# A selective scan with its products in the SBUF slot of the state instead of two PSUM banks

## The chip, the cores and the metric

One Trainium2 chip, one of its cores. The metric is the device time of one execution in microseconds (us), the median of the runs.

## The reference, cut to what matters

The input is x with 2 x 2048 rows of 128 features. A Mamba layer (256 inner channels, 16 states per channel, 4 convolution taps) is followed by a layer of 8 experts, of which each row takes one. The change lies in the selective scan of the Mamba layer:

```
delta = softplus(dt @ dt_proj_w + dt_proj_b)
A = -exp(A_log)
dA  = exp(delta[..., None] * A)                       # per channel d and state n
dBu = delta[..., None] * Bm[:, :, None, :] * u[..., None]
h   = dA_t * h + dBu_t                                # along the time t
y   = einsum('bdn,bn->bd', h, C_t)                    # summed over the 16 states
y   = (y + u * D) * silu(z);  out = y @ out_proj_w;  residual + out
```

## The kernel before, in words

Everything is float32. The 4096 rows are worked through in 8 chunks of 512 time steps (`CHUNKS`, C = 512). The channels lie across partitions and time along the columns. 256 channels x 16 states are 32 tiles of 128 partitions x 512 columns (K = 32 per chunk): a partition holds one of 32 channels (DG) for one of four states (S), so a group of four tiles (J = 4) covers 32 channels with all 16 states, and there are G = 8 groups in a chunk, 64 in all.

Engines run programs of their own, written out by hand, each in its own order; semaphores join them. `walk` runs the body for chunk 0, in a loop for chunks 1 to 5, and for chunks 6 and 7. For each tile k of a chunk:

- ScalarE (`exp_tile`, L608) makes da = exp(a_rep * delta_rep) into a ring of 8 SBUF slots (`DA_RING`), waiting on scan_done for the slot.
- TensorE (`spread_w`, L749) spreads w = delta * u of a group's channels over the partitions into one of two PSUM banks, w_ps.
- VectorE (`mul`, L437) multiplies w_ps, in PSUM, by the replicated B, bc_rep, in SBUF. The product dbu goes to one of two PSUM banks, dbu0 and dbu1, by the parity of k.
- VectorE (`scan`, L449) runs the recurrence along time: h = da * h + dbu, starting from a carry column, into a ring of 16 SBUF slots (`H_RING`). Its streams are da (SBUF) and dbu (PSUM).
- GpSimd (POOL), once a group of four tiles is scanned: it copies the four end states to carry (L354) and multiplies the four h tiles in place by the replicated C (L362), 2048 columns in one instruction, both sources in SBUF.
- TensorE (`sum_states`, L767) sums the states of two groups, eight tiles, into y_ps, and counts nsum_done; so a pair of groups gives back eight slots of h.

VectorE's order is two products, two scans, and so on (`body`); in between, twice a chunk, `gate` (L425) multiplies y_ps by silu(z): for the half before at k = 10, for the current one at k = 26. A product waits for w_ps (wrep_ready), for bc_rep at k = 0, and on scan_done for the dbu bank, that is for the scan two tiles before. A scan waits for da (exp_done), for its product (mul_done), at every eighth k on nsum_done for the slot of h, and at the start of a group on carry_saved.

POOL also does four steps of the softplus of the next chunk, in groups 2 to 5, one ahead of the copy and multiply of its group (`softplus_step`, L334, L338, L341 and L345, each 1024 columns, SBUF only). SP's queue carries the DMAs that replicate B, C and delta across partitions; its transfers for chunk f + 1 wait on mul_done and hc_done of the chunk before and on exp_done.

Before the loop, TensorE writes 16 small matmuls for the replicated A into dbu0 and VectorE copies them out to a_rep (L472). After the loop comes the expert layer, with routing on VectorE, POOL and TensorE, and 39 tiles of rows gathered and scattered by POOL's indirect DMAs. Of it the text below uses, on VectorE, L1183 (scans over 32 columns, two SBUF sources), L1185 and L1211 (two SBUF sources), L1193 (one SBUF source) and L1215 (one SBUF source and a scalar per partition); on POOL, L1092 (a power of 16 columns) and L1094 (a product of 1248 columns), both out of SBUF.

Of the kernel before, what the change touches and what calls it, by code (L numbers as in the profile page):

```python
# [13 lines left out]
def mamba_layer(nc, x, in_proj_w, conv_w, conv_b, x_proj_w, dt_proj_w, dt_proj_b, A_log, D, out_proj_w,  # L14
# [6 lines left out]
    DIN, N = A_log.shape  # L21
# [9 lines left out]
    S, DG = 4, 32  # L31
    Q = P // DG
    G = HALVES * Q
    J = N // S
    K = G * J
    DA_RING, H_RING = 8, 16
# [5 lines left out]
    with ExitStack() as ctx:  # L42
        def sb(name, shape):
            return ctx.enter_context(nc.sbuf_tensor(name, shape, F32))

        def bank(name):
            return ctx.enter_context(nc.psum_tensor(name, [P, C], F32))

        def sem(name):
            return ctx.enter_context(nc.semaphore(name))  # L50
# [9 lines left out]
        a_neg = sb("a_neg", [P, HALVES, N])  # L60
# [7 lines left out]
        spread = sb("spread", [P, Q, P])  # L68
# [29 lines left out]
        da = sb("da", [P, DA_RING, C])  # L98
        h = sb("h", [P, H_RING, C])
# [3 lines left out]
        small_in = base[0:W1.shape[0], 0:3, :]  # L103

        w_ps = [bank("w_ps0"), bank("w_ps1")]
        dbu = [bank("dbu0"), bank("dbu1")]
        y_ps = [bank("y_ps0"), bank("y_ps1")]
        pa = [bank("pa0"), bank("pa1")]

# [58 lines left out]
        scan_done = sem("scan_done")  # L168
        carry_saved = sem("carry_saved")
        hc_done = sem("hc_done")  # L170
        nsum_done = sem("nsum_done")
# [35 lines left out]
        def at(i, n):  # L207
            return bass.ds(i, n)

        def slot(f):  # L210

            return f + f // SEQ_CHUNKS
# [153 lines left out]
        def _(dve):  # L366
            v = nc.vector
# [61 lines left out]
            def mul(f, k):  # L429
                gr, j = divmod(k, J)  # L430
                if j == 0:
                    dve.wait_ge(wrep_ready, G * f + gr + 1)
                if k == 0:
                    dve.wait_ge(bcrep_landed, 64 * f + 64)
                if not isinstance(f, int) or K * f + k >= 2:
                    dve.wait_ge(scan_done, K * f + k - 1)
                v.tensor_tensor(dbu[k % 2][:, :], w_ps[gr % 2][:, :],  # L437
                                bc_rep[:, at(f % 2, 1), j, :].rearrange("p o t -> p (o t)"),
                                ALU.mult).then_inc(mul_done, 1)

            def scan(f, k):
                gr, j = divmod(k, J)
                dve.wait_ge(exp_done, K * f + k + 1)
                dve.wait_ge(mul_done, K * f + k + 1)
                if k % 8 == 0 and (not isinstance(f, int) or 4 * f + k // 8 >= 2):
                    dve.wait_ge(nsum_done, 4 * f + k // 8 - 1)
                if j == 0 and (not isinstance(f, int) or f >= 1):
                    dve.wait_ge(carry_saved, K * f - K + J * gr + J)
                v.tensor_tensor_scan(h[:, k % H_RING, :], da[:, k % DA_RING, :], dbu[k % 2][:, :],  # L449
                                     carry[:, at(slot(f), 1), k], ALU.mult, ALU.add).then_inc(scan_done, 1)  # L450

            inner_variances(1, EARLY, BLOCKS)
# [15 lines left out]
            dve.wait_ge(arep_mm, 1)  # L468
            for gr in range(G):
                for st in range(S):  # L470
                    src = dbu[0][DG * st:DG * st + DG, N * gr:N * gr + N].rearrange("p (j s) -> p j s", s=S)
                    last = v.tensor_copy(a_rep[DG * st:DG * st + DG, gr, :], src[:, :, st])  # L472
            last.then_inc(arep_ready, 1)
            dve.wait_ge(arep_ready, 1)
# [1 line left out]
            def body(f, first, second, finish):  # L476
                for k in range(0, K, 2):
                    if finish and k == 10:
                        gate(f - 1, 1)
                    if k == 26:  # L480
                        gate(f, 0)
                    mul(f, k)
                    mul(f, k + 1)
                    scan(f, k)
                    scan(f, k + 1)
# [3 lines left out]
            for i in range(SCORED):  # L489
                last = v.bn_stats(stats[:, i, :], x_all[:, i, :])  # L490
# [200 lines left out]
        def _(pe):  # L691
            t = nc.tensor
# [96 lines left out]
            project_z(0, y_ps)  # L789
            pe.wait_ge(aneg_ready, 2)  # L790
            for gr in range(G):
                last = t.matmul(dbu[0][:, N * gr:N * gr + N], spread[:, gr % Q, :], a_neg[:, gr // Q, :], start=True, stop=True)
            last.then_inc(arep_mm, 1)
            project_u(1, 0)
            project_u(1, 1)
# [3 lines left out]
            for i in range(3):  # L799
                last = t.transpose(y_ps[0][:, E * i:E * i + E], small_in[:, i, :], ident[0:E, 0:E])  # L800
# [605 lines left out]
def program(nc, mamba_inputs, ffn_inputs, out):  # L1406
    x = mamba_inputs[0]
    T, DM = x.shape[0] * x.shape[1], x.shape[2]
    EXT = DM + 5
    bc_scratch = nc.dram_tensor("bc_scratch", (32, 512), F32, kind="Internal").ap()  # L1410
    x_rows = nc.dram_tensor("x_rows", (T, EXT), F32, kind="Internal").ap()
    E, F, D = ffn_inputs[3].shape
    w1_turned = nc.dram_tensor("w1_turned", (D, E, F), F32, kind="Internal").ap()
    w2_turned = nc.dram_tensor("w2_turned", (D, E, F), F32, kind="Internal").ap()
    blocks = T // P
    scored = blocks - 2 * (512 // P)
    centroids, gamma, beta, W1, b1, W2, b2 = ffn_inputs
    with ExitStack() as ctx:
        x_ext = ctx.enter_context(nc.sbuf_tensor("x_ext", [P, blocks, EXT], F32))
        small_t = ctx.enter_context(nc.sbuf_tensor("small_t", [P, 3, E], F32))  # L1420
        score = ctx.enter_context(nc.sbuf_tensor("score", [P, blocks, E], F32))
        x1_mv = ctx.enter_context(nc.sbuf_tensor("x1_mv", [P, blocks, 2], F32))
        mamba_layer(nc, *mamba_inputs, W1, W2, w1_turned, w2_turned, bc_scratch, x_ext[:, :, 0:DM],
                    (centroids, gamma, beta), small_t, score, x1_mv)
        expert_layer(nc, x_ext, small_t, score, x1_mv, scored, W1, b1, W2, b2, w1_turned, w2_turned, x_rows, out)
# [26 lines left out]
```

## Time and profile before

| | us |
|---|---|
| median of 3 runs | 676.22 |
| lowest and highest run | 675.74 and 676.23 |
| the profiled execution | 677.56 |
| its span in the trace | 675.8 |

The profiled execution has a time of its own, 677.56 us, and the trace covers a span of 675.8 us of it; the rest lies around the span. PE is TensorE's matmul, PEld its weight load, DVE VectorE, ACT ScalarE, POOL GpSimd, SP the engine that issues most DMAs. In a group of instructions, "out<-in" names the tiles, then come partitions x columns and the count; "busy" is the time in which at least one of the group ran, then the mean duration of one, and the idle time of the engine just before them with what ended it. Instructions of one engine can overlap a little, so the busy time can be less than count times mean.

### The profile page before, as it was taken

Reading aid. Unit: us, or ns where it says so; the run is one execution under the profiler, and the core shown is the slowest. Engines: PE = TensorE matmul, PEld = TensorE weight load, DVE = VectorE, ACT = ScalarE, POOL = GpSimd, SP = SyncE. Lnnn points to the kernel's source line nnn. Section 1 sums busy time; section 2 is a strip of 40 time slices with the busy share of each in tenths; the row PEclk is TensorE's granted clock in tenths of the full one; section 3 lists DMA queues with packets and bytes.
Section 4 is the critical chain, followed back from the end, with each engine's and each line's share of the span. In section 5 each row is a group of like instructions: output and inputs, shape, how many; then the busy total and the mean of one; then the engine's idle time right before and its main releaser. Section 6 shows DMA issues by size and latency. Waiting matters only on the chain. (4 is left out here: it accounts for less than half of the span.)

```text
span 675.8 us, 8904 instructions
## 1 busy us (share of the span) xinstructions
PE 486.8 (72%) x1999; PEld 234.6 (35%) x1999; DVE 573.2 (85%) x976; ACT 384.9 (57%) x660; POOL 477.3 (71%) x282
## 2 busy tenths in 40 slices
PE   0896668877886986787698674777884614978883
PEld 0342212222331322233133221323441413977773
DVE  2469999999999999999999999999997592755553
ACT  1578955774785667577567656644551102656552
POOL 5504797698679769858967975996665444777774
PEclk9997879887987988799798786977897855999998
DMA  7074625404603531450362147147102497878760
GB/s 183 4 160 93 125 65 106 85 20 104 128 0 78 110 65 31 97 124 0 89 120 44 42 104 203 29 96 206 74 0 124 144 245 272 323 282 296 260 229 17
DMA packets 45965, 80.69 MB, mean 119 GB/s; under 512 B 9006, under 2 KB 18546, under 8 KB 45681
## 3 DMA queue, kind: packets, MB, share of 16 engines
q1 hardware_dynamic: 41408, 74.67, 41.0%
q0 software_dynamic: 2496, 4.76, 2.8%
q10 hardware_dynamic: 2032, 0.95, 0.7%
q8 instruction: 9, 0.15, 0.1%
q14 instruction: 20, 0.16, 0.1%
HBM read 31.46 MB, written 9.45 MB: 61 GB/s over the span
## 5 line engine op out<-in xcount | busy, mean ns | idle before, releaser
L449 DVE TENSOR_TENSOR_SCAN h<-da,carry,dbu 128x512 f32<-128x512 f32 x256 | 313.8, 1268 | 1.6 <-ACT da L608 1.6
L362 POOL TENSOR_TENSOR h<-h,bc_rep 128x2048 f32<-128x2048 f32 x64 | 289.9, 4529 | 12.6 <-POOL carry L354 12.6
L608 ACT ACTIVATE da<-delta_rep,a_rep 128x512 f32<-128x512 f32 x256 | 173.1, 716 | 98.2 <-DVE h L449 97.5
L437 DVE TENSOR_TENSOR dbu<-w_ps,bc_rep 128x512 f32<-128x512 f32 x256 | 163.5, 687 | 0.0
L767 PE MATMUL y_ps<-h,gather 128*32 128x512 f32 x512 | 137.8, 688 | 25.5 <-POOL h L362 25.5
L749 PE MATMUL w_ps<-w,spread 128*128 (+1 forms) x128 | 82.2, 728 | 71.4 <-DVE dbu L437 70.5
L767 PEld LDWEIGHTS y_ps<-h,gather 128*32 128x32 f32 x512 | 30.4, 125 | 138.7 <-issue 94.2
L354 POOL COPY carry<-h 128x4 f32 (+1 forms) x64 | 12.1, 189 | 83.0 <-DVE h L449 83.0
L712 PE MATMUL pa<-xn_t,w_tap 128*128 (+1 forms) x128 | 59.6, 612 | 1.6 <-ACT xn_t L531 1.0
L749 PEld LDWEIGHTS w_ps<-w,spread 128*128 128x128 f32 x128 | 22.8, 212 | 109.0 <-issue 69.5
L1103 POOL DMA_INDIRECT rows<-x_rows,id_in x39 | 38.2, 978 | 21.3 <-issue 10.7
L1114 POOL DMA_INDIRECT out<-done_rows,id_out x39 | 39.6, 1015 | 17.7 <-issue 10.0
L1380 PE MATMUL f_bank<-xhat_t,now 128*128 128x128 f32 x312 | 45.0, 290 | 1.3 <-ACT xhat_t L1297 1.3
L1241 DVE TENSOR_SCALAR xhat<-rows 128x128 f32<-128x128 f32 x39 | 14.2, 365 | 36.9 <-DMA rows<-x_rows,id_in 36.9
L1297 ACT ACTIVATE xhat_t<-f_bank,now 128x128 f32<-128x128 f32 x39 | 17.9, 458 | 45.8 <-PE f_bank L1369 45.1
L1391 PE MATMUL f_bank<-now,hidden_t 128*128 128x128 f32 x312 | 42.4, 280 | 0.0
L1380 PEld LDWEIGHTS f_bank<-xhat_t,now 128*128 128x128 f32 x312 | 40.2, 201 | 2.0 <-issue 1.9
L1391 PEld LDWEIGHTS f_bank<-now,hidden_t 128*128 128x128 f32 x312 | 38.7, 195 | 0.2
L1313 ACT ACTIVATE hidden_t<-f_bank,now 128x128 f32<-128x128 f32 x78 | 24.4, 364 | 21.2 <-PE f_bank L1380 21.2
L712 PEld LDWEIGHTS pa<-xn_t,w_tap 128*128 128x128 f32 x128 | 24.2, 194 | 34.8 <-issue 33.5
L334 POOL TENSOR_TENSOR delta<-e,delta 128x1024 f32<-128x1024 f32 x7 | 16.5, 2361 | 27.3 <-ACT delta L585 27.3
L1250 DVE TENSOR_SCALAR hidden_t<-f_bank,now 128x128 f32<-128x128 f32 x78 | 23.7, 345 | 6.6 <-PE f_bank L1380 6.3
(188 smaller groups left out, 614.5 us busy)
## 6 DMA issues: line engine op xcount, KB each, us to landing
now<-record SPq DMA_DIRECT2D x39, 579.0 KB, 3.8
bc_rep<-bc_scratch SPq DMA_DIRECT2D x32, 512.0 KB, 10.1
delta_rep<-delta SPq DMA_DIRECT2D x256, 64.0 KB, 2.0
record<-w_turned SPq DMA_DIRECT2D x2, 2048.0 KB, 11.0
x_rows<-x_ext SPq DMA_DIRECT2D x4, 532.0 KB, 8.5
x_ext<-in_L_attn_x SPq DMA_DIRECT2D x4, 512.0 KB, 9.8
xn_t<-in_L_ffn_W SPq DMA_DIRECT2D x1, 2048.0 KB, 9.5
w_turned<-xn_t SPq DMA_DIRECT2D x1, 2048.0 KB, 14.4
```

What stands on the lines that cost most here:

```text
L362: g.tensor_tensor(hk, hk, c_rep, ALU.mult).then_inc(hc_done, J)
L437: v.tensor_tensor(dbu[k % 2][:, :], w_ps[gr % 2][:, :], bc_rep[:, at(f % 2, 1), j, :].rearrange("p o t -> p (o t)"), ALU.mult).then_inc(mu ...
L449: v.tensor_tensor_scan(h[:, k % H_RING, :], da[:, k % DA_RING, :], dbu[k % 2][:, :], carry[:, at(slot(f), 1), k], ALU.mult, ALU.add).then_ ...
L608: a.activation(da[:, k % DA_RING, :], delta_rep[:, gr, :], ACT.Exp, scale=a_rep[:, gr, j:j + 1]).then_inc(exp_done, 1)
L712: last = t.matmul(pa[half][:, :], w_tap[:, k, P * half:P * half + P], xn_t[:, xn_cols(n, k)], start=(k == 0), stop=(k == TAPS - 1))
L749: t.matmul(w_ps[gr % 2][:, :], spread[:, q, :], w[:, at(f % 2, 1), half, :].rearrange("p o t -> p (o t)"), start=True, stop=True).then_inc ...
L767: last = t.matmul(y_ps[half][DG * q:DG * q + DG, :], gather[:, :], h[:, k % H_RING, :], start=False, stop=(j == J - 1))
L1103: g.indirect_dma_start(out=rows[:, u, :], out_offset=None, in_=x_rows, in_offset=IndexOn(id_in[:, i:i + 1], 0)).then_inc(rows_in[u], 16)
L1114: g.indirect_dma_start(out=out, out_offset=IndexOn(id_out[:, i:i + 1], 0), in_=done_rows[:, i % RING, :], in_offset=None, bounds_check=T - ...
L1313: last = a.activation(hidden_t[:, u % 2, P * c:P * c + P], bk[2 + u % 2][:, P * c:P * c + P], ACT.Relu, bias=now[:, u, B1_AT + c:B1_AT + c ...
L1380: last = t.matmul(bk[2 + 2 * half + u % 2][:, P * c:P * c + P], now[:, u, W1_AT + f0:W1_AT + f0 + P], xhat_t[:, u % 2, :], start=True, sto ...
L1391: last = t.matmul(bk[6 + u % 2][:, 0:D], hidden_t[:, u % 2, P * c:P * c + P], now[:, u, W2_AT + D * c:W2_AT + D * c + D], start=(c == 0), ...
```

## The change

The product is written to the slot of h that its scan will fill, `h[:, k % H_RING, :]` in SBUF, and the scan reads its second stream there and overwrites it in place. The two banks dbu0 and dbu1 are gone; one bank, a_ps, is left for the replicated A ahead of the loop. The product no longer waits on scan_done. As it is now the first to write the slot, the wait on nsum_done at every eighth k stands in front of the product and no longer in front of the scan.

```diff
         w_ps = [bank("w_ps0"), bank("w_ps1")]
-        dbu = [bank("dbu0"), bank("dbu1")]
+        a_ps = bank("a_ps")
         y_ps = [bank("y_ps0"), bank("y_ps1")]
...
                 if k == 0:
                     dve.wait_ge(bcrep_landed, 64 * f + 64)
-                if not isinstance(f, int) or K * f + k >= 2:
-                    dve.wait_ge(scan_done, K * f + k - 1)
-                v.tensor_tensor(dbu[k % 2][:, :], w_ps[gr % 2][:, :],
+                if k % 8 == 0 and (not isinstance(f, int) or 4 * f + k // 8 >= 2):
+                    dve.wait_ge(nsum_done, 4 * f + k // 8 - 1)
+                v.tensor_tensor(h[:, k % H_RING, :], w_ps[gr % 2][:, :],
                                 bc_rep[:, at(f % 2, 1), j, :].rearrange("p o t -> p (o t)"),
                                 ALU.mult).then_inc(mul_done, 1)
...
                 dve.wait_ge(exp_done, K * f + k + 1)
                 dve.wait_ge(mul_done, K * f + k + 1)
-                if k % 8 == 0 and (not isinstance(f, int) or 4 * f + k // 8 >= 2):
-                    dve.wait_ge(nsum_done, 4 * f + k // 8 - 1)
                 if j == 0 and (not isinstance(f, int) or f >= 1):
                     dve.wait_ge(carry_saved, K * f - K + J * gr + J)
-                v.tensor_tensor_scan(h[:, k % H_RING, :], da[:, k % DA_RING, :], dbu[k % 2][:, :],
+                v.tensor_tensor_scan(h[:, k % H_RING, :], da[:, k % DA_RING, :], h[:, k % H_RING, :],
                                      carry[:, at(slot(f), 1), k], ALU.mult, ALU.add).then_inc(scan_done, 1)
...
-                    src = dbu[0][DG * st:DG * st + DG, N * gr:N * gr + N].rearrange("p (j s) -> p j s", s=S)
+                    src = a_ps[DG * st:DG * st + DG, N * gr:N * gr + N].rearrange("p (j s) -> p j s", s=S)
...
-                last = t.matmul(dbu[0][:, N * gr:N * gr + N], spread[:, gr % Q, :], a_neg[:, gr // Q, :], start=True, stop=True)
+                last = t.matmul(a_ps[:, N * gr:N * gr + N], spread[:, gr % Q, :], a_neg[:, gr // Q, :], start=True, stop=True)
```

## Rows read from the trace of the kernel before

**Rows 1.** The page: busy time of each engine, its share of the span, instructions.

```profile
PE 486.8 (72%) x1999; PEld 234.6 (35%) x1999; DVE 573.2 (85%) x976; ACT 384.9 (57%) x660; POOL 477.3 (71%) x282
```

**Rows 2.** Busy time by stage, the chunk loop: stretch and length, then each engine.

```profile
50.00:515.00 465.00, 354.24 (x1153) 129.70 (x1152) 463.33 (x530) 301.38 (x461) 360.28 (x155) 0.87 0.37 84
```

**Rows 3.** Groups of instructions by line: busy us, mean ns, idle before.

```profile
L449 DVE TENSOR_TENSOR_SCAN h<-da,carry,dbu 128x512 f32<-128x512 f32 x256 | 313.8, 1268 | 1.6 <-ACT da L608 1.6
L362 POOL TENSOR_TENSOR h<-h,bc_rep 128x2048 f32<-128x2048 f32 x64 | 289.9, 4529 | 12.6 <-POOL carry L354 12.6
...
L437 DVE TENSOR_TENSOR dbu<-w_ps,bc_rep 128x512 f32<-128x512 f32 x256 | 163.5, 687 | 0.0
...
L334 POOL TENSOR_TENSOR delta<-e,delta 128x1024 f32<-128x1024 f32 x7 | 16.5, 2361 | 27.3 <-ACT delta L585 27.3
...
L354 POOL COPY carry<-h 128x4 f32 (+1 forms) x64 | 12.1, 189 | 83.0 <-DVE h L449 83.0
...
L425 DVE TENSOR_TENSOR yg<-y_ps,zg 128x512 f32<-128x512 f32 x16 | 10.8, 672 | 6.4 <-PE y_ps L767 6.4
```

**Rows 4.** Timeline of one group on VectorE and POOL: start us, us, what.

```profile
57.39 1.27 DVE L437 TENSOR_TENSOR dbu<-w_ps,bc_rep 128x512 f32<-128x512 f32 x2
...
57.63 0.19 POOL L354 COPY carry<-h 128x4 f32<-128x4 f32 x1 [25.63 <-DVE h L449]
...
58.05 4.52 POOL L362 TENSOR_TENSOR h<-h,bc_rep 128x2048 f32<-128x2048 f32 x1 [0.23 <-POOL carry L354]
...
58.57 2.44 DVE L449 TENSOR_TENSOR_SCAN h<-da,carry,dbu 128x512 f32<-128x512 f32 x2
...
62.11 2.44 DVE L449 TENSOR_TENSOR_SCAN h<-da,carry,dbu 128x512 f32<-128x512 f32 x2
...
64.47 1.27 DVE L437 TENSOR_TENSOR dbu<-w_ps,bc_rep 128x512 f32<-128x512 f32 x2
```

**Rows 5.** Instructions of one line: duration ns min/median/max, first and last start.

```profile
L449 DVE TENSOR_TENSOR_SCAN h<-da,carry,dbu x256: 1250/1269/1290, 51.5 to 513.5; 128x512 f32<-128x512 f32 x128
...
L362 POOL TENSOR_TENSOR h<-h,bc_rep x64: 4507/4528/4549, 58.1 to 515.3; 128x2048 f32<-128x2048 f32 x64
...
L1183 DVE TENSOR_TENSOR_SCAN upto<-ones,block_count x8: 199/202/225, 542.3 to 543.2; 128x32 f32<-128x32 f32 x8
```

**Rows 6.** Timeline after the loop: VectorE with SBUF sources, and POOL.

```profile
540.33 5.79 POOL L1092 TENSOR_TENSOR f_rstd<-f_var,f_half 128x16 f32<-128x16 f32 x2 [1.16 <-DVE f_var L1177]
...
542.33 1.04 DVE L1183 TENSOR_TENSOR_SCAN upto<-ones,block_count 128x32 f32<-128x32 f32 x8
543.40 0.42 DVE L1185 TENSOR_TENSOR more<-upto,rows_of 128x256 f32<-128x256 f32 x1
...
544.93 0.18 DVE L1193 TENSOR_SCALAR neg_exp<-neg_exp 128x32 f32<-128x32 f32 x1
...
548.52 1.45 DVE L1211 TENSOR_TENSOR is_tile<-tile_of,tile_at 128x1248 f32<-128x1248 f32 x1
```

**Rows 7.** Timeline of a steady chunk: POOL beside VectorE, and PE's sum.

```profile
232.22 4.53 POOL L362 TENSOR_TENSOR h<-h,bc_rep 128x2048 f32<-128x2048 f32 x1 [0.39 <-POOL carry L354]
...
232.44 2.44 DVE L449 TENSOR_TENSOR_SCAN h<-da,carry,dbu 128x512 f32<-128x512 f32 x2
...
250.12 4.54 POOL L362 TENSOR_TENSOR h<-h,bc_rep 128x2048 f32<-128x2048 f32 x1 [0.17 <-POOL carry L354]
...
254.60 2.37 POOL L338 TENSOR_TENSOR delta<-delta,ln 128x1024 f32<-128x1024 f32 x1
...
261.86 5.16 PE L767 MATMUL y_ps<-h,gather 128*32 128x512 f32 x16 [2.34 <-POOL h L362]
...
267.68 1.27 DVE L437 TENSOR_TENSOR dbu<-w_ps,bc_rep 128x512 f32<-128x512 f32 x2
```

**Rows 8.** Timeline after the loop: VectorE and POOL read SBUF side by side.

```profile
550.01 3.00 DVE L1215 TENSOR_SCALAR carried<-is_tile,part_of 128x1248 bf16<-128x1248 f32 x1
550.05 2.28 POOL L1094 TENSOR_TENSOR carried<-is_tile,block_of 128x1248 bf16<-128x1248 f32 x1 [3.93 <-DVE is_tile L1211]
```

## The prediction

> **What bounds the kernel now.** I read the page's busy shares first: VectorE (DVE) is busy 573.2 us of 675.8, more than any other engine [rows 1]. The second view is the table by stage: from 50 to 515 us, the chunk loop, DVE works 463.3 of 465 us, while POOL works 360, PE 354 and ACT 301 [rows 2]. Whatever lengthens or shortens DVE's queue in that stretch moves the end by as much. The third view, the costliest groups, says what fills it: 256 products (L437, 687 ns) and 256 scans (L449, 1268 ns), with only 1.6 us of waiting in front of the scans [rows 3]. In order of time [rows 4] the pattern is two products, two scans: a pair of products starts 1.18 us before its scans (57.39 to 58.57), a pair of scans 2.36 us before the next products (62.11 to 64.47). A group of four states, two such rounds, takes 57.39 to 64.47 = 7.08 us; 64 groups make 453 us of the 465.
>
> The reader should look beside DVE in the same rows. After each group POOL copies four end states (0.19 us) and multiplies the group by C in one instruction of 4.52 us, reading h and bc_rep from SBUF. It runs beside three scans and the products between them, and neither side shows it: the 256 scans last 1250 to 1290 ns, the 64 multiplies 4507 to 4549 [rows 5]. Each scan has one of its two streams in SBUF (da) and one in PSUM (dbu); each product likewise (bc_rep, w_ps).
>
> **The change, part by part.** *Counts.* No instruction, DMA or queue entry is added, removed or moved; SP, ACT and PE run what they ran. The sixteen small matmuls and the copies that make a_rep use a bank under another name: nothing.
>
> *The product's write goes to SBUF instead of PSUM.* The nearest row is the gate (L425): also a PSUM and an SBUF source of 512 columns, but an SBUF result, 672 ns against 687 [rows 3]. So 15 ns less each, 256 x 15 = 4 us. Bounds: 0 and -4.
>
> *The scan reads its second stream from SBUF.* The nearest rows are the eight scans of 32 columns with both streams in SBUF, 1.04 us for all, the median 202 ns [rows 5, 6]: (1.04 - 0.202) / 7 = 0.120 us from start to start. Today's pair takes 2.44 us, one scan 1.268, so 1.17 us from start to start [rows 3, 4]. What of that goes by the column? Two other instructions with two SBUF sources, L1185 with 256 columns in 0.42 us and L1211 with 1248 in 1.45 [rows 6], give (1.45 - 0.42) / 992 = 1.04 ns a column. If a scan takes two such steps a column (an estimate), 32 columns are 66 ns and 512 are 1063, and 54 and 109 ns are left. I take the difference, 55 ns x 256 = 14 us less; bounds 0 and -14, as a slightly dearer column would explain it too.
>
> *The semaphore waits.* The product's wait on scan_done goes; it was met already, as DVE runs in order (L437 shows no idle [rows 3]). The wait on nsum_done moves from scan k to product k, for every eighth k, so it stands 1.18 us earlier, and two products and two scans queue behind it. The tightest place I found is product 24 of a steady chunk: PE's sum of states 8 to 15 runs 261.86 to 267.02, the product starts at 267.68 [rows 7]. The slack is 0.66 us, so the moved wait costs nothing as long as DVE is no faster against POOL than today.
>
> *The scan against POOL* is the term that decides. From now on both streams of the scan come from SBUF. The bounds: zero, as for today's one-stream scans [rows 5], and full exclusion, as in one place after the loop [rows 8]. There a TENSOR_SCALAR over 1248 columns (L1215) starts at 550.01 and lasts 3.00 us; POOL's L1094 starts 0.04 us later, lasts 2.28 us, and ends at 552.33. L1215 ends 0.68 us after that. The two-source L1211 just before it, with the same 1248 columns and POOL idle, took 1.45 us [rows 6]. So L1215 did nothing while POOL ran and then went through its columns twice as fast as L1211, that is with two SBUF elements fetched at a time. The new scan shares this with L1215 and not with today's scan. One row seems to speak against it: the 32-column scans and L1185, with two SBUF sources, run beside POOL's L1092 and are not stretched [rows 6]. But neither is L1193 in there, a TENSOR_SCALAR like the one that was held, and L1092 takes 2.9 us for 16 columns: it hardly reads. POOL's multiply by C goes through 2048 columns in 4.53 us, 2.2 ns each, and L1094 through 1248 in 2.28, 1.8 ns each: both read all the time. So I take L1215 beside L1094 as the nearest row, and let the two engines take turns.
>
> The Trainium skill (SBUF — State Buffer, section Who interferes with whom) says that a DVE instruction with two SBUF inputs contends with a GpSimd instruction that reads SBUF, exclusively for the whole instruction, and that one with a single SBUF input does not. The trace agrees with the second half [rows 5]; on the first half, L1092 held up no scan for its whole 2.9 us [rows 6], so "the whole instruction" does not fit every POOL instruction here.
>
> Price per group, by [rows 4]: POOL's multiply starts at 58.05, in the middle of the products, and holds until 62.57; the scan that today starts at 58.57 would start at 62.57, 4.00 us later. The products before it stay hidden, as does the copy. POOL gets there first by 0.52 us; the smallest margin I saw is 0.22 us, 232.22 against 232.44 [rows 7], and there the delay would be 4.31. 63 such multiplies have scans behind them (the last has none): 63 x 4.00 = 252 us. The softplus steps of POOL (L334 and three lines like it, 7 x 2.36 us each, 28 in all [rows 3]) mostly follow a multiply back to back: L338 starts at 254.60, the multiply before it ends at 254.66 [rows 7]. Behind it waits a scan, so each costs between 1.18 us (if it slips in beside a pair of products) and 2.36. I take 2.36, as there is normally a scan waiting by then: 28 x 2.36 = 66 us.
>
> **Sum.** 677.56 us is the profiled execution's own time (span 675.8, 1.8 around it). 677.56 + 252 + 66 - 14 - 4 = 977.6. The median of the runs is 676.22, 1.3 below the profiled one: **976 us**.
>
> Bounds of this case: POOL's SBUF-reading instructions in the loop take 289.9 + 12.1 + 28 x 2.36 = 368 us [rows 3]. None may overlap a scan, all may overlap products and gates, 128 x 1.18 + 16 x 0.67 = 162 us. With perfect packing 368 - 162 = 206 are added, less 18: 676 + 206 - 18 = 864. With no overlap at all 676 + 368 = 1044.
>
> **Rivals.**
>
> *No exclusion; the SBUF operands only save* (not slower). Place: the scans of the loop. For it: today POOL and DVE share the stretch without a trace of each other [rows 5], L1215 is another kind of instruction, and the short scans after the loop run freely [rows 6]. Against: [rows 8]. The price is the two savings, 676 - 18 = 658, but then the moved wait binds: by state 24 DVE would be 12 rounds x 0.14 us = 1.7 us earlier against a slack of 0.66, so about 1 us comes back in each of 7 chunks: 658 to 665, likeliest 664. It decides from the first group on: the scan behind a multiply then lasts 1.2 us. The Trainium skill (VectorE: DVE Perf Modes, the section on the TRN2 errata) points this way too, with a fixed cost of 58 cycles from SBUF and 120 from PSUM, which as an estimate is 65 ns per scan, 16 us in all; no run shows yet whether a scan follows that. If the savings are not there either, the time stays within 0.2%, about 1.4 us, which is what a measurement can tell from no change.
>
> *The two engines share the access element by element.* POOL reads 2 x 2048 elements in 4.53 us, 1.1 ns each. Four scans would take 4 x 512 turns from it, 2.26 us, so a group costs POOL 4.53 + 0.19 + 0.23 (the gap between copy and multiply [rows 4]) + 2.26 = 7.21 us against DVE's 7.08; with four softplus steps a chunk is 8 x 7.21 + 9.4 = 67 us instead of 58. POOL would become the bound: 7 x 9 + 1 = 64 us more, some 740. For it: POOL has 23% idle in the loop [rows 2]. Against: L1215 made no progress at all beside POOL.
>
> *DVE wins every contest and POOL starves* until h's 16 slots are full. DVE then stands at the moved nsum_done wait, and the work goes in series. That is the upper end, 1044, and belongs to the exclusion case.
>
> **How the numbers follow.** Exclusion 0.80 (976, 864 to 1044); sharing 0.10; no exclusion 0.10, of which 0.07 is faster and 0.03 the same. The range is that of the exclusion case, 864 to 1044, and leaves out the two others. Slower by over 0.2%: 0.80 + 0.10 = 0.90.
>
> **What would show it.** Right: the scans' median stays near 1.2 us but the first scan behind each multiply lasts some 5.2 us, ending about 1.2 us after POOL's multiply; the mean of L449 rises by 318 / 256 = 1.24 us to about 2.45; POOL's multiply stays at 4.53; POOL's share in the loop falls towards a half; a group repeats every 11 us. Wrong in who waits: POOL's multiply gets long and the scans don't. Wrong in the mechanism: scans of one length, near 1.2 us, or both groups stretched evenly (sharing). A long idle of DVE in front of L437 behind PE's sums would mean that the moved wait binds.

## The result and the profile after

The changed kernel takes 969.33 us (median of 4 runs, 968.28 to 970.52) against 676.23 (675.74 to 677.31): a ratio of 1.4325, 95% interval 1.4303 to 1.4348. The forecast was 976 us, 864 to 1044.

First the page of the changed kernel, busy time by engine, then the stage table for its chunk loop. They answer to [rows 1, 2].

```profile
PE 538.0 (56%) x1999; PEld 249.7 (26%) x1999; DVE 864.9 (89%) x976; ACT 391.8 (41%) x660; POOL 508.9 (53%) x282
```

```profile
50.00:806.00 756.00, 404.73 (x1153) 144.56 (x1152) 755.97 (x533) 308.28 (x461) 392.13 (x156) 0.74 0.23 53
```

The loop has grown from 465 to 756 us, by 291 us; the trace's whole span has grown by as much, from 675.8 to 966.5 us (the medians differ by 293). DVE still has next to no idle time in the loop, and it runs as many instructions in all as before. So the time lies inside DVE's records. The groups by line say in which; the line numbers have moved by two, L447 is the scan (L449 before), L437 the product.

```profile
L447 DVE TENSOR_TENSOR_SCAN h<-da,carry,h 128x512 f32<-128x512 f32 x256 | 605.1, 2403 | 0.0
L362 POOL TENSOR_TENSOR h<-h,bc_rep 128x2048 f32<-128x2048 f32 x64 | 289.4, 4523 | 12.6 <-POOL carry L354 12.2
L354 POOL COPY carry<-h 128x4 f32 (+1 forms) x64 | 18.5, 289 | 316.1 <-DVE h L447 316.1
L437 DVE TENSOR_TENSOR h<-w_ps,bc_rep 128x512 f32<-128x512 f32 x256 | 161.2, 669 | 0.0
L334 POOL TENSOR_TENSOR delta<-e,delta 128x1024 f32<-128x1024 f32 x7 | 21.2, 3024 | 53.6 <-ACT delta L583 53.6
```

Against [rows 3]: the scans went from 313.8 to 605.1 us, +291.3. The product's record is 18 ns shorter, POOL's multiply as long as ever. A mean of 2403 ns hides two kinds of scan, so the next view is by line (min/median/max), against [rows 5]:

```profile
L447 DVE TENSOR_TENSOR_SCAN h<-da,carry,h x256: 1251/1269/5429, 51.3 to 804.0; 128x512 f32<-128x512 f32 x128
```

The median scan has not changed by a nanosecond; some last up to 5.4 us. The timeline of DVE and POOL in a group without a softplus step, against [rows 4], shows where they stand; it is taken engine by engine:

```profile
415.33 1.27 DVE L437 TENSOR_TENSOR h<-w_ps,bc_rep 128x512 f32<-128x512 f32 x2
416.52 2.44 DVE L447 TENSOR_TENSOR_SCAN h<-da,carry,h 128x512 f32<-128x512 f32 x2
418.89 1.26 DVE L437 TENSOR_TENSOR h<-w_ps,bc_rep 128x512 f32<-128x512 f32 x2
420.07 6.19 DVE L447 TENSOR_TENSOR_SCAN h<-da,carry,h 128x512 f32<-128x512 f32 x2
426.18 1.26 DVE L437 TENSOR_TENSOR h<-w_ps,bc_rep 128x512 f32<-128x512 f32 x2
```

```profile
419.13 0.19 POOL L354 COPY carry<-h 128x4 f32 x1 [6.57 <-DVE h L447]
419.49 4.51 POOL L362 TENSOR_TENSOR h<-h,bc_rep 128x2048 f32<-128x2048 f32 x1 [0.17 <-POOL carry L354]
```

POOL's multiply starts at 419.49, during the products, and ends at 424.00. The scan pair starts by the profile at 420.07 and ends at 426.26, that is 2.26 us after the multiply. It waits inside its own record: no idle time and no semaphore shows it. The pair costs 6.19 us, not 2.44: 3.75 more. The trace has 42 pairs beside a multiply alone; they last 3.70 to 4.17 us longer than 2.44, 3.80 on average. A group takes 10.85 us in place of 7.08. The pair that has no multiply beside it takes 2.44 us as before.

With a softplus step behind the multiply, in the same kernel:

```profile
382.89 8.22 DVE L447 TENSOR_TENSOR_SCAN h<-da,carry,h 128x512 f32<-128x512 f32 x2
```

```profile
382.31 4.50 POOL L362 TENSOR_TENSOR h<-h,bc_rep 128x2048 f32<-128x2048 f32 x1 [0.17 <-POOL carry L354]
386.77 3.26 POOL L341 TENSOR_TENSOR delta<-delta,relu 128x1024 f32<-128x1024 f32 x1
```

Here both sides wait. The multiply ends at 386.81, one scan goes and ends at 387.89, the softplus step waits for it (3.26 us in place of 2.36, so 0.90 longer), then the second scan waits for the step, which ends at 390.03. The pair lasts 8.22 us, 2.03 more than without the step.

### The profile page after: what moved, and what is told of

The parts are those of the page before. It is cut to its first block and busy times, and to the rows that moved or that the text cites. A ratio compares the mean times of both kernels' runs of the same rounds, so it can differ in the third digit from the quotient of the medians.

```text
span 966.5 us, 8848 instructions
## 1 busy us (share of the span) xinstructions
PE 538.0 (56%) x1999; PEld 249.7 (26%) x1999; DVE 864.9 (89%) x976; ACT 391.8 (41%) x660; POOL 508.9 (53%) x282
## 5 line engine op out<-in xcount | busy, mean ns | idle before, releaser
L447 DVE TENSOR_TENSOR_SCAN h<-da,carry,h 128x512 f32<-128x512 f32 x256 | 605.1, 2403 | 0.0
L606 ACT ACTIVATE da<-delta_rep,a_rep 128x512 f32<-128x512 f32 x256 | 179.5, 719 | 361.5 <-DVE h L447 360.8
L362 POOL TENSOR_TENSOR h<-h,bc_rep 128x2048 f32<-128x2048 f32 x64 | 289.4, 4523 | 12.6 <-POOL carry L354 12.2
L747 PE MATMUL w_ps<-w,spread 128*128 (+1 forms) x128 | 109.8, 953 | 303.5 <-DVE h L437 302.8
L354 POOL COPY carry<-h 128x4 f32 (+1 forms) x64 | 18.5, 289 | 316.1 <-DVE h L447 316.1
L437 DVE TENSOR_TENSOR h<-w_ps,bc_rep 128x512 f32<-128x512 f32 x256 | 161.2, 669 | 0.0
L765 PE MATMUL y_ps<-h,gather 128*32 128x512 f32 x512 | 144.2, 714 | 18.9 <-POOL h L362 18.9
L747 PEld LDWEIGHTS w_ps<-w,spread 128*128 128x128 f32 x128 | 27.7, 265 | 351.2 <-DVE h L437 217.0
L710 PE MATMUL pa<-xn_t,w_tap 128*128 (+1 forms) x128 | 61.7, 629 | 1.4 <-ACT xn_t L529 1.0
L334 POOL TENSOR_TENSOR delta<-e,delta 128x1024 f32<-128x1024 f32 x7 | 21.2, 3024 | 53.6 <-ACT delta L583 53.6
L758 PE MATMUL y_ps<-u,diag_d 128*128 (+1 forms) x32 | 29.3, 1017 | 0.0
```

The source lines that it names most:

```text
L362: g.tensor_tensor(hk, hk, c_rep, ALU.mult).then_inc(hc_done, J)
L437: v.tensor_tensor(h[:, k % H_RING, :], w_ps[gr % 2][:, :], bc_rep[:, at(f % 2, 1), j, :].rearrange("p o t -> p (o t)"), ALU.mult).then_inc ...
L606: a.activation(da[:, k % DA_RING, :], delta_rep[:, gr, :], ACT.Exp, scale=a_rep[:, gr, j:j + 1]).then_inc(exp_done, 1)
L710: last = t.matmul(pa[half][:, :], w_tap[:, k, P * half:P * half + P], xn_t[:, xn_cols(n, k)], start=(k == 0), stop=(k == TAPS - 1))
L747: t.matmul(w_ps[gr % 2][:, :], spread[:, q, :], w[:, at(f % 2, 1), half, :].rearrange("p o t -> p (o t)"), start=True, stop=True).then_inc ...
L758: t.matmul(y_ps[half][:, :], diag_d[:, half, :], u[:, at(f % UZ, 1), half, :].rearrange("p o t -> p (o t)"), start=True, stop=False)
```

## The experiments

The theory: a scan with both streams in SBUF and a POOL instruction that reads SBUF exclude each other. Each run is the changed kernel with one edit.

**not_in_place.** The change also lets the scan overwrite its own stream. Here the product lies two slots further on:

```diff
-                if k % 8 == 0 and (not isinstance(f, int) or 4 * f + k // 8 >= 2):
-                    dve.wait_ge(nsum_done, 4 * f + k // 8 - 1)
-                v.tensor_tensor(h[:, k % H_RING, :], w_ps[gr % 2][:, :],
+                if (k + 2) % 8 == 0 and (not isinstance(f, int) or 4 * f + (k + 2) // 8 >= 2):
+                    dve.wait_ge(nsum_done, 4 * f + (k + 2) // 8 - 1)
+                v.tensor_tensor(h[:, (k + 2) % H_RING, :], w_ps[gr % 2][:, :],
...
-                v.tensor_tensor_scan(h[:, k % H_RING, :], da[:, k % DA_RING, :], h[:, k % H_RING, :],
+                v.tensor_tensor_scan(h[:, k % H_RING, :], da[:, k % DA_RING, :], h[:, (k + 2) % H_RING, :],
```

> Each product goes to the slot of h two tiles further on, so the scan reads its second stream from SBUF but no longer from the slot that it writes. Theory (a scan with two SBUF streams and a reading POOL instruction exclude each other): nothing changes, 965 to 975 us, scan pairs behind a multiply 6.2 us. Rival (overwriting its own stream in place, or its slot, holds the scan up): back near 676 us, all scan pairs 2.45 us.

Measured: 969.73 us in one run, and its scans last up to 5429 ns, as in the changed kernel. Working in place has nothing to do with it.

**second_psum and first_psum.** One of the scan's two streams is replaced by a bank of PSUM that is filled once; all else stays.

```diff
+        z_ps = bank("z_ps")
...
+            t.matmul(z_ps[:, :], ident[:, :], spread[:, :, :].rearrange("p q m -> p (q m)"), start=True, stop=True)
...
-                v.tensor_tensor_scan(h[:, k % H_RING, :], da[:, k % DA_RING, :], h[:, k % H_RING, :],
+                v.tensor_tensor_scan(h[:, k % H_RING, :], da[:, k % DA_RING, :], z_ps[:, :],
...
+                v.tensor_tensor_scan(h[:, k % H_RING, :], z_ps[:, :], h[:, k % H_RING, :],
```

(The first of the two added scan lines is second_psum, the last one first_psum.)

> As product_only, but the scan's second stream is a bank of PSUM that TensorE fills once ahead of the loop (zeros and ones), so that TensorE's waits in the loop stay those of the change. The product, in SBUF, is computed and not read (B and delta*u are left out of the recurrence). Theory (two SBUF streams are all that costs, and the 26 us of product_only came from TensorE's wait on the scans, which I had put in): 674 to 679 us, no scan over 1.3 us, next to no wait of a product for TensorE's sums. Rival (the product's way into SBUF or the moved wait costs some 26 us): near 700 us, with waits of L437 for TensorE's sums of 10 us and more.

> The other way about: the scan's second stream is the product in h's slot, overwritten in place as in the change, and its first stream is that bank of PSUM in place of da (the decay is left out; ScalarE still computes da). Theory (it matters that both streams come from SBUF, not which): as second_psum within 3 us. Rival (the second stream by itself, read from SBUF, contends with POOL): near 969 us.

Measured: 678.12 us for second_psum, ratio to before 1.0025 (1.0008 to 1.0042), and 681.22 for first_psum, 1.0056 (1.0033 to 1.0078), just outside the 3 us between the two that I had expected. The views by line, of second_psum and then of first_psum:

```profile
L438 DVE TENSOR_TENSOR h<-w_ps,bc_rep x256: 664/680/696, 49.8 to 511.2; 128x512 f32<-128x512 f32 x128
L448 DVE TENSOR_TENSOR_SCAN h<-da,carry,z_ps x256: 1252/1269/1285, 51.0 to 513.0; 128x512 f32<-128x512 f32 x128
```

```profile
L448 DVE TENSOR_TENSOR_SCAN h<-z_ps,carry,h x256: 1254/1272/1283, 51.3 to 516.3; 128x512 f32<-128x512 f32 x128
```

With either stream in PSUM no scan is held. In second_psum the scans reach from 51.0 to 513.0, 462.0 us, as long as before (51.5 to 513.5 [rows 5]): the product's write into SBUF shows neither a cost nor a saving, and the moved wait appears with 0.2 us. In first_psum the product waits 2.3 us for TensorE's sums in three places, so there the moved wait does bind a little. The remaining microsecond or two of either stays open.

**product_only** was an earlier form of second_psum, with w_ps as the second stream. For that TensorE had to wait longer before overwriting w_ps:

```diff
-                    pe.wait_ge(mul_done, K * f + J * gr - J)
+                    pe.wait_ge(scan_done, K * f + J * gr - J)
...
-                v.tensor_tensor_scan(h[:, k % H_RING, :], da[:, k % DA_RING, :], h[:, k % H_RING, :],
+                v.tensor_tensor_scan(h[:, k % H_RING, :], da[:, k % DA_RING, :], w_ps[gr % 2][:, :],
```

> The product goes to h's slot in SBUF and the wait is moved, as in the change, but the scan takes its second stream from w_ps in PSUM (the factor B is left out of the recurrence; TensorE waits on the scans before it overwrites w_ps). Theory (two SBUF streams are what matters): back to the time of before or a little under, 672 to 677 us, no scan over 1.3 us. Rival (the product's writing to SBUF, or the moved wait, costs): well above 680 us. The term of 4 us that I forecast for the cheaper product shows here by itself: 672 if it is real, 676 if not.

Measured: 702.73 us, ratio 1.0385 (1.0361 to 1.0408). The theory's 672 to 677 us missed, and the time lies on the rival's side. No scan exceeded 1280 ns, so it was not exclusion. Its waits of DVE and TensorE:

```profile
DVE h L447 <- ACT da L606: 12.2, 6, 2.3
DVE h L437 <- PE y_ps L765: 10.9, 15, 2.0
```

```profile
PE w_ps L747 <- DVE h L447: 109.3, 29, 6.8
```

TensorE stood 109.3 us behind DVE for w_ps, 70.5 before. All that is queued behind that wait came later: the sums of states, for which the product now waited 10.9 us at the moved nsum_done, and the projections for ScalarE, whose late exponentials cost another 12.2. In second_psum, without that wait of mine, these two are down to 0.2 and 1.6 us. So the rival's second half holds: the moved wait has little slack, and a TensorE that runs late is enough to make it cost time.

**pool_memset, pool_pow, pool_half** change what POOL does instead of what DVE does. The three added lines are one for each run, in this order; pool_pow also has a new SBUF tile, pow_out.

```diff
-                    g.tensor_tensor(hk, hk, c_rep, ALU.mult).then_inc(hc_done, J)
+                    g.memset(hk, 0.5).then_inc(hc_done, J)
...
+                    g.tensor_tensor(pow_out[:, :], var_eps[:, EARLY:BLOCKS], neg_half[:, EARLY:BLOCKS], ALU.pow).then_inc(hc_done, J)
...
+                    g.tensor_tensor(hk[:, 0:J // 2, :], hk[:, 0:J // 2, :], c_rep[:, 0:J // 2, :], ALU.mult).then_inc(hc_done, J)
```

> POOL's multiply by C is replaced by a memset of the same 2048 columns of h, which writes and reads nothing (the multiply by C is left out). Theory (only POOL's reading excludes the scan): the multiplies' share of the loss is gone and the softplus steps' 56 us stay, 676 + 56 = 732 us. Rival (POOL's writing excludes it too): at 0.86 ns a column (from POOL's memsets of 256 and 512 columns, 0.31 and 0.53 us) a memset is 1.9 us, starts 0.5 us behind the group's last scan and holds the next scan from 1.2 to 2.4 us: 63 x 1.2 = 76 us more, 808 us.

> POOL's multiply by C is replaced by a power of 24 columns into a tile of its own (the multiply by C is left out); such an instruction took 4.16 us before, about as long as the multiply, but reads only 2 x 24 columns. Theory (what excludes is POOL's reading, not the length of its instruction): scan pairs behind it stay at 2.45 us, 732 us in all. Rival (any POOL instruction with SBUF sources holds the way in for its whole length): each still holds the next scan until it ends, 0.5 + 4.16 - 1.2 = 3.5 us, 63 times: 732 + 220 = 950 us.

> POOL multiplies only two of the four tiles of a group by C, 1024 columns, about 2.36 us as in the softplus steps (C is left out of the other two tiles). Theory (the loss is the POOL instruction's length less what lies beside products): each group loses 4.52 - 2.36 = 2.16 us less, 63 x 2.16 = 136: 969 - 136 = 833 us. Rival (a fixed price of a collision, or of the handing over): stays above 930 us.

Measured, one run each beside 677.93 us for the kernel before: 734.42, 724.73 and 833.65 us. The timelines, one scan pair and the POOL instruction beside it; first pool_memset:

```profile
441.94 2.45 DVE L447 TENSOR_TENSOR_SCAN h<-da,carry,h 128x512 f32<-128x512 f32 x2
```

```profile
441.35 1.80 POOL L362 MEMSET h<- 128x2048 f32 x1
```

then pool_pow:

```profile
446.71 2.45 DVE L448 TENSOR_TENSOR_SCAN h<-da,carry,h 128x512 f32<-128x512 f32 x2
```

```profile
446.17 4.16 POOL L363 TENSOR_TENSOR pow_out<-var_eps,neg_half 128x24 f32<-128x24 f32 x1 [0.23 <-POOL carry L355]
```

and pool_half:

```profile
460.13 4.03 DVE L447 TENSOR_TENSOR_SCAN h<-da,carry,h 128x512 f32<-128x512 f32 x2
```

```profile
459.56 2.35 POOL L362 TENSOR_TENSOR h<-h,bc_rep 128x1024 f32<-128x1024 f32 x1 [0.17 <-POOL carry L354]
```

A POOL instruction that only writes 2048 columns holds no scan up. Nor does a power, which lasts almost as long as the multiply but reads only 24 columns from each of two tiles. A multiply of half the columns holds the pair 4.03 - 2.44 = 1.59 us. What is left in pool_memset, 734.42 - 677.93 = 56.5 us, belongs to the 28 softplus steps, 2.0 us each: all 28 scans that are held in its trace stand beside one. In pool_pow 46.8 us are left, less than the 56 expected, and again all 28 held scans stand beside a softplus step; together they are 46.9 us too long, so the power itself costs the scans nothing. The other way about it does wait: 22 of the 64 powers came in while a scan ran and lasted 5.0 us, and 28 of the copies of four end states lasted 1.1 us in place of 0.19.

**pool_pieces.** The multiply in four instructions:

```diff
-                    g.tensor_tensor(hk, hk, c_rep, ALU.mult).then_inc(hc_done, J)
+                    for j in range(J):
+                        g.tensor_tensor(hk[:, j, :], hk[:, j, :], c_rep[:, j, :], ALU.mult).then_inc(hc_done, 1)
```

> POOL's multiply of a group is cut into four instructions of 512 columns, some 1.2 us each; all work is done. Theory (exclusion goes by instruction, and the way in changes hands between them): pieces and scans alternate and more of the pieces comes to lie beside products, about 1.1 us less per group: 969 - 63 x 1.1 = 900 us (880 to 930). Rival (POOL keeps the way in over a run of instructions): 969 us or, with four times the start-up, above.

Measured: 865.79 us, ratio to before 1.2787 (1.2759 to 1.2815). The way in to SBUF does change hands between instructions. More is saved than I had worked out, so the time lies below the 880 to 930 us expected: 103.5 / 63 = 1.6 us per group, softplus steps included. A group of this kernel on DVE and on POOL, without such a step and with a gate:

```profile
481.02 1.26 DVE L438 TENSOR_TENSOR h<-w_ps,bc_rep 128x512 f32<-128x512 f32 x2
482.20 3.89 DVE L448 TENSOR_TENSOR_SCAN h<-da,carry,h 128x512 f32<-128x512 f32 x2
486.01 0.66 DVE L426 TENSOR_TENSOR yg<-y_ps,zg 128x512 f32<-128x512 f32 x1
486.59 1.27 DVE L438 TENSOR_TENSOR h<-w_ps,bc_rep 128x512 f32<-128x512 f32 x2
487.79 2.85 DVE L448 TENSOR_TENSOR_SCAN h<-da,carry,h 128x512 f32<-128x512 f32 x2
```

```profile
481.60 6.78 POOL L363 TENSOR_TENSOR h<-h,bc_rep 128x512 f32<-128x512 f32 x4
```

The four pieces last 6.78 us in all, as they wait too, and hold the two pairs for (3.89 - 2.44) + (2.85 - 2.44) = 1.86 us in place of 3.75. It is the best of the versions that have both streams in SBUF and leave no work out, and still 189 us behind the kernel before; no version here beats that one.

## Why the prediction held, and where it did not

- **DVE's queue is the bound: held.** The loop grew by 291 us and the scans' busy time by 291.3; DVE is busy for 755.97 of its 756 us.
- **Exclusion, argued from L1215 beside L1094 [rows 8]: held, and shown.** One stream in PSUM, whichever, removes it, and a POOL instruction that reads little or nothing holds no scan up. The signs came out close to what was named: a mean scan of 2.40 us (forecast 2.45), a group of 10.85 (11), POOL busy in 52% of the loop. The Trainium skill (SBUF — State Buffer, section Who interferes with whom) says that two SBUF inputs contend with a GpSimd instruction that reads, not with one that only writes. By these runs that holds for the scan. The same section frees an instruction with a single SBUF input only outside the 2-port modes, a condition that the prediction leaves out; L1215, with one SBUF source, was held all the same [rows 8]. That whoever starts first has the way in "for the whole instruction" (same page, section SBUF: two separate sides) holds for the multiply but not for pool_pow's power, 4.16 us beside scans that took 2.45 a pair.
- **The multiply's price, 4.00 us: mis-sized, 3.80.** In the pair shown the multiply ended 3.93 us after the scan's start, and the held pair then needed 2.26 us and not 2.44: some 0.18 us of it goes by during the wait. 63 x 3.80 = 239, where 252 was forecast.
- **The softplus steps, 2.36 us: mis-sized, 1.9.** All scan pairs together are 293 us too long, so 54 are left for the 28 steps; pool_memset gives 56.5. 66 was forecast.
- **The savings, 14 and 4 us: wrong, both nothing.** A pair of undisturbed scans takes 2.44 us with its stream in PSUM or SBUF. The 55 ns were read off scans of 32 columns and belong to the length, as the prediction allowed; the product's record got 18 ns shorter, but a pair still stands 1.18 us ahead of its scans. The fixed costs of 58 and 120 cycles in the Trainium skill (VectorE: DVE Perf Modes, the section on the TRN2 errata), by which the prediction estimated 65 ns less per scan, make no difference to this scan: its median is 1269 ns in both kernels.
- **The sum.** 239 + 54 = 293 in the scan pairs, less the 1.6 that scans had waited before [rows 3], fits the loop's 291; the medians differ by 293. The forecast of +300 came that close by luck: two terms too large by 25 us together met a saving of 18 that did not exist.
- **The lower bound, 864 us, was too strict a rule.** Without the savings it would have been 882, and pool_pieces, doing all the work, ran in 866. The rule let no record of POOL overlap one of a scan. But the side that waits already has its start-up behind it when the other ends: the softplus step above ended 2.14 us after the scan that it waited for, against 2.36 undisturbed, and the scan pair 2.26 us after the multiply, against 2.44. So some 0.2 us overlap when the way in changes hands, and in pool_pieces it does so more often. That is a likely reason; no run shows it by itself.
- **The moved nsum_done wait: free in the changed kernel, as forecast**, since DVE became slower against POOL. With DVE as fast as before it cost 0.2 us in second_psum and 2.3 in first_psum; with TensorE late, in product_only, 10.9.

## What to carry to other kernels

Where VectorE and GpSimd both run without pause, count the SBUF streams of VectorE's instructions: here a second one set the scan against GpSimd's multiplies and softplus steps, which read two SBUF tiles over 1024 or 2048 columns, and a PSUM operand that looked like a detour was what kept them apart. Such a stall has no idle time and no semaphore; look for a record whose maximum is far above its median, and compare its end with the end of what the other engine was doing. If the two must share, try shorter GpSimd instructions: four pieces of 512 columns lost 189 us, one of 2048 lost 293.

## What the runs showed that I had not expected

- The losing side shows the wait in its own record, on both engines: the scan up to 5429 ns for a median of 1269, POOL's softplus step 3.26 us for 2.36.
- A POOL instruction need not read much to be held: a copy of 4 columns, 0.19 us by itself, lasted 1.1 us when it came in during a scan, and a power of 24 columns 5.0 us in place of 4.16 (pool_pow).
- Length is not what holds a scan: a POOL power of 24 columns, 4.16 us, and a memset of 2048, 1.80 us, left the scans beside them at 2.45 us a pair, where a multiply of 1024 columns, 2.35 us, made it 4.03.
- TensorE's mean granted clock in the loop fell from 0.87 [rows 2] to 0.74, a mean over its two levels; it waited for w_ps 302.8 us in place of 70.5. That costs nothing here, as DVE waited for nothing in the loop.
